# Four 64x64 products in the quarters of TensorE's array in place of one 128x128 product, for one small stage of a long kernel

**Trace summary.** How to read it: one execution, slowest core, us unless ns; L and a number is a source line. 1 busy time by engine, 2 the same in 40 slices (tenths; PEclk the granted TensorE clock), 3 DMA queues, 4 the chain that set the end, 5 groups by cost and what they waited for, 6 DMA issues and landing times.

```text
span 702.1 us, 11676 instructions
## 1 busy us (share of the span) xinstructions
PE 692.4 (99%) x3574; PEld 607.2 (86%) x3574; DVE 455.5 (65%) x1072; ACT 308.4 (44%) x574; POOL 16.7 (2%) x25
## 2 busy tenths in 40 slices
PE   8999999999999999999999999999999999999997
PEld 8999999788888888888888888888888888888876
DVE  5621214777667766777686867676767676767657
ACT  5411214544444443545453535353636363535353
POOL 4100002100000000000000000000000000000000
PEclk9999999999999999999999999999999999999999
DMA  9400156577777787878787778787878787878893
GB/s 333 138 34 30 61 150 212 196 255 269 266 270 266 269 276 258 279 256 274 263 279 261 277 233 306 241 301 233 294 247 285 261 282 264 276 264 284 269 367 118
DMA packets 89519, 170.24 MB, mean 242 GB/s; under 512 B 9762, under 2 KB 14754, under 8 KB 89506
## 3 DMA queue, kind: packets, MB, share of 16 engines
q1 hardware_dynamic: 89218, 169.68, 71.5%
q10 hardware_dynamic: 288, 0.40, 0.3%
HBM read 161.66 MB, written 8.39 MB: 242 GB/s over the span
## 4 chain that ended last, share of the span: by engine, by line
PE 95%; DVE 2%; DMA 2%; issue 0%; ACT 0%; POOL 0%; DVEq 0%; POOLq 0%
PE d_base L970 23%; PE c L943 23%; PE d_m L977 15%; PE r L866 7%; PE r L920 7%; PE c L866 5%; PE r L909 4%; PE c L959 3%; PE d_base L866 2%; DMA mask_in<-in_mask 1%; PE c L957 1%; PE c L970 1%; PE r L977 1%; PE r L954 1%; DMA m_raw<-in_w 1%; DVE last_out L834 0%
## 5 line engine op out<-in xcount | busy, mean ns | idle before, releaser
L943 PE MATMUL c<-pv_hi,yt 128*128 128x448 f32 (+1 forms) x512 | 183.8, 387 | 0.0
L970 PE MATMUL d_base<-q_hi,x3t 128*128 128x512 f32 (+1 forms) x488 | 176.7, 393 | 0.0
L479 ACT ACTIVATE sign<-mask_in 128x1024 fp32r<-128x1024 int32 x124 | 129.1, 1055 | 72.9 <-DMA mask_in<-in_mask 72.7
L977 PE MATMUL d_m<-sign,x3t 128*128 128x512 f32 x480 | 141.7, 391 | 0.0
L498 ACT ACTIVATE x_raw<-x3b 32x128 f32<-32x128 f32 x248 | 76.1, 307 | 86.2 <-DVE x3b L671 43.9
L943 PEld LDWEIGHTS c<-pv_hi,yt 128*128 128x128 f32 x512 | 96.2, 188 | 19.4
L970 PEld LDWEIGHTS d_base<-q_hi,x3t 128*128 128x128 f32 x488 | 91.5, 188 | 18.3
L977 PEld LDWEIGHTS d_m<-sign,x3t 128*128 128x128 f32 x480 | 90.1, 188 | 18.1
L642 DVE TENSOR_SCALAR sign<-mask_in 128x1024 fp32r<-128x1024 int32 x124 | 84.2, 691 | 29.5 <-DMA mask_in<-in_mask 27.6
L943 PE MATMUL c<-pv_lo,yt 128*128 128x512 f32 (+1 forms) x256 | 97.3, 380 | 0.0
L970 PE MATMUL d_base<-q_lo,x3t 128*128 128x512 f32 (+1 forms) x244 | 95.5, 391 | 0.0
(11 more groups left out here) (143 smaller groups left out, 794.6 us busy)
## 6 DMA issues: line engine op xcount, KB each, us to landing
mask_in<-in_mask SPq DMA_DIRECT2D x248, 512.0 KB, 5.8
x_in<-in_x SPq DMA_DIRECT2D x16, 512.0 KB, 4.2
out_x<-out_sb SPq DMA_DIRECT2D x30, 256.0 KB, 3.8
q_raw<-in_w3t SPq DMA_DIRECT2D x8, 512.0 KB, 5.9
last_mask<-in_mask SPq DMA_DIRECT2D x8, 512.0 KB, 8.5
m_raw<-in_m2ext SPq DMA_DIRECT2D x7, 580.0 KB, 9.2
a_raw<-in_labelers SPq DMA_DIRECT2D x30, 128.0 KB, 2.7
m_raw<-in_w SPq DMA_DIRECT2D x6, 512.0 KB, 3.2
```

The source lines that it names most:

```text
L479: nc.scalar.activation(sign[:, s % RING, :, :], mask_in[:, s % RING, :, :], ACT.Copy, scale=2.0, bias=-1.0).then_inc(sign_odd, 1)
L943: ins = mm(c_ps[h][:, 0:n_cols], yt[:, k, a, :], b[:, k, cols], start=(k == 0 and n == 0), stop=False)
L970: ins = mm(ps, x3t_of(k, end, slice(a, a + 2)), b[:, k, cols], start=(k == 0 and n == 0), stop=(k == KT - 1 and n == 2))
L977: ins = mm(ps[:, :], x3t_of(k, end, slice(2 * b, 2 * b + 2)), signs[:, b, :], start=(k == 0), stop=(k == KT - 1))
```

**Timings so far.**

| | before |
|---|---|
| time, median of 3 runs | 707.99 us (703.92 to 710.06) |
| profiled execution: its own time, its span | 703.93 us, 702.1 us |
| PE busy | 692.4 us, 99% of the span |
| PE weight load busy | 607.2 us, 86% |
| VectorE, ScalarE busy | 455.5 us, 308.4 us |
| share of PE in the chain that ended last | 95% |
| of it, y's line (L909) | 4% |
| granted clock of TensorE, mean | 0.999 |
| mean busy share of the DMA engines in the loop | 0.7 to 0.8 |

**Computes.**

```python
x = x + x @ W0.T + 0.5 * (x @ labeler_A[itok_B_0_2]) @ lora_B.T         # L0, per batch low rank
x = x + einsum('bct,bcd->bdt', x, w1[itok_B_0_15])                          # L1: mixes the 64 rows of a batch
x = x + x @ W2.T + 2 * (gated experts of rank 16, top 2 of 8)           # L2
x = x + x @ W3.T + b + coeff[b] * (x @ (2 * mask[b] - 1))               # L3, mask 1024x1024 per batch
```

**Change tried.** Each of y's eight products per pair is cut into four of 64 rows by 64 features by 64 columns: two batches (row halves of the array, weights and data from partitions 0 to 63 or 64 to 127) and two halves of the 128 features (output partitions 0 to 63 or 64 to 127). The blocks of `g` off the diagonal, all zero, are no longer multiplied. Batch 0 writes the bank `r2`, batch 1 `r1`, each with all eight feature blocks. The writes to `yt` are then by batch and not by feature half: they have the same size, and read the same two banks. Both waits at the start now also count up a semaphore, `y_go`, that nothing waits for.

```diff
-        def y_half(yh):
-            return yt[:, 4 * yh:4 * yh + 4]
+        def y_cols(b):
+            return slice(TOK * b, TOK * b + TOK)
...
-            def y_hi(t, yh, ps):
-                act.wait_ge(y_done, 2 * t + yh + 1)
-                hi(y_half(yh)[:, :, 0, :], in4(ps)).then_inc(y_hi_ok, 1)
+            def y_hi(t, b, ps):
+                act.wait_ge(y_done, 2 * t + b + 1)
+                hi(yt[:, :, 0, y_cols(b)], in8(ps)).then_inc(y_hi_ok, 1)
...
-            def y_part(t, yh, ps):
-
-                if yh == 0:
-                    pe.wait_ge(x_ok, 16 * (t + 1))
-                    pe.wait_ge(g_ok, t + 1)
-                for k in range(4):
-                    n = P * (4 * yh + k)
-                    ins = mm(ps[:, P * k:P * k + P], x_in[:, n:n + P], g[:, :], start=True, stop=True)
-                ins.then_inc(y_done, 1)
+            def y_parts(t):
+
+                pe.wait_ge(x_ok, 16 * (t + 1)).then_inc(y_go, 1)
+                pe.wait_ge(g_ok, t + 1).then_inc(y_go, 1)
+                for k in range(KT):
+                    for f in range(0, P, TOK):
+                        for b, ps in enumerate((r2, r1)):
+                            rows = slice(TOK * b, TOK * b + TOK)
+                            ins = mm(ps[f:f + TOK, TOK * k:TOK * k + TOK], x_in[rows, P * k + f:P * k + f + TOK],
+                                     g[rows, rows], start=True, stop=True)
+                            if k == KT - 1 and f > 0:
+                                ins.then_inc(y_done, 1)
...
             def iteration(t, fill):
-                y_part(t, 0, r2)
-                y_part(t, 1, r1)
+                y_parts(t)
```

More of the change, by code:

```diff
@@ L195, in layers_kernel @@
         x_ok, g_in, g_ok = sem("x_ok"), sem("g_in"), sem("g_ok")
+        y_go = sem("y_go")
         y_done, y_hi_ok, y_lo_ok = sem("y_done"), sem("y_hi_ok"), sem("y_lo_ok")
@@ L245, in quadrant, with in8 @@
             return half_of(h, end, True)[BLK * j:BLK * j + BLK, :, 3 * (i // 2), at_c:at_c + BLK], src
-        def in4(ps):
-            return ps[:, :].rearrange("p (k n) -> p k n", k=4)
+        def in8(ps):
+            return ps[:, :].rearrange("p (k n) -> p k n", k=KT)
         def pair_a(tile):
@@ L629, in make_g, with y_lo @@
                 add_diag(g[:, :]).then_inc(g_ok, 1)
-            def y_lo(t, yh, ps):
-                dve.wait_ge(y_hi_ok, 2 * t + yh + 1)
-                lo(y_half(yh)[:, :, 1, :], in4(ps), y_half(yh)[:, :, 0, :]).then_inc(y_lo_ok, 1)
+            def y_lo(t, b, ps):
+                dve.wait_ge(y_hi_ok, 2 * t + b + 1)
+                lo(yt[:, :, 1, y_cols(b)], in8(ps), yt[:, :, 0, y_cols(b)]).then_inc(y_lo_ok, 1)
             dve.wait_ge(tables_ok, TABLES)
@@ L1080, in _ @@
                     pe.wait_ge(p_lo_ok, 3 * KT)
-                    y_part(0, 0, r2)
-                    y_part(0, 1, r1)
+                    y_parts(0)
             pe.wait_ge(b2_lo_ok, 1)
```

**Predicted.** The prediction took TensorE to bound the kernel: 13.6 us saved in y by quarters running side by side, less 5.4 us for changes of shape, leaves 8 us of gain, about 700 us, range 693 to 717 us.

**Effect.** The edit saved 0.98% of the run time.

The changed kernel takes 699.97 us (median of 10 runs, 697.35 to 702.09), the kernel before 705.22 us in 10 runs beside it (703.81 to 710.06). The ratio is 0.9902, with a 95% interval of 0.9879 to 0.9926: 0.7 to 1.2% faster. The medians are 5.2 us apart. The spans of the two profiled executions, each among the shortest of its kernel, are 702.1 and 695.5 us, 6.6 us apart.

What follows compares the result with a forecast made beforehand.

Steps and rivals of the forecast that it cites:

- TensorE is the limit: Whole loop: TensorE busy 99% of the span, chain of waits on it for 95%, so y's time moves the end almost one for one.
- the four quarters run side by side: In y: 64 small records take 16 steps of 0.053 us, 0.85 us in place of 1.70; 13.6 us less over 16 pairs.
- two changes of the array's shape: Entering and leaving y: emptying the array costs an estimated 0.17 us, twice a turn, 5.4 us in all.
- the slower outcome that the prediction named: In y: small records or their loads go one after another, y 3.4 us, kernel about 740 us; chance 0.23 for over 1% slower.
- The two terms of y's sum: Per pair at y: 1.70 us falls to 0.85 us, less two array emptyings of 0.17 us; 8 us gain over 16 pairs.
- a record's pace halves with its columns: In y: a record with half the streamed columns costs 0.053 us in place of 0.106 us.
- a way to lose: In y: weight loads may set the pace, since a 64-column record with full weights still takes 0.11 us; overlap between quarters unknown.
- The writes to yt don't matter: After y: low parts are done at 321.88 us, before their first reader at 323.69; both banks coming together costs at most 0.85 us.

**Why the prediction was right.**

The forecast was 700 us, 8 us less than before, by this sum: TensorE is the limit, so y's time counts one for one; the four quarters run side by side, which halves y from 1.70 to 0.85 us; two changes of the array's shape give 0.34 us of it back; and the writes to `yt` lie inside their slack. The time came out at 699.97 us, 0.7 to 1.2% less than the kernel before. That the figure of 700 us was met so closely is luck in part: the gain was 5.2 us between the medians, not 8. The forecast started from 708 us, the median of three runs, and the median of ten was 705.22 us.

**The main cause is that records of different quarters run side by side.** y's stage took 1.09 us in place of 1.70 us, and with the same 64 records in an order in which neighbours share a quarter it took 3.33 us and the kernel 732.52 us. That is the slower outcome that the prediction named (small records one after the other, y at 3.4 us), and it was the order of the loops that decided which of the two came. The Trainium skill says in "TensorEngine Tiling (Array Packing)", section Key Properties, that different tiles can load weights and multiply in parallel; the starts of the changed kernel, four in 0.060 us, agree.

**Both splits are needed.** With the batches split alone, y took 1.93 us and the kernel 710.91 us (0.4 to 0.9% slower than before), though half of the products were gone. With the features split alone y took 1.89 us and the kernel 711.68 us (0.6 to 1.0% slower). In the first, doubling the streamed columns of most records left y at 1.93 us, so it was not the streaming that held the pace. With the same rows and streamed columns but 64 weight columns, all in one quarter, the records came mostly 0.058 us apart, where those of a row half were 0.112 us apart, which leaves the load of 128 weight columns. In the second, the loads are of 64 columns, but each record streams 128, and a pair still took 0.110 us. Only with both halved does the pace fall to 0.06 us. The Trainium skill says in "TensorE: Matmul & The Clock Gate", section LDWEIGHTS (loading the stationary operand), that a load's time goes with its columns and not with its rows. The load records agree: 192 ns for 128 rows by 128 columns, 188 ns for 64 by 128, 137 ns for 128 by 64 and 135 ns for 64 by 64. The prediction took it that a record's pace halves with its columns, and had the weight load only as a way to lose: it did not say that leaving out the zeros is worth nothing without the split of the features.

**The two terms of y's sum held.** The prediction took 0.106 us per record of before, the stage's time divided by 16, and half of it after; from start to start the records were 0.112 us apart before, and four quarters 0.060 us. Over 16 that is 0.83 us less, where the forecast had 0.85. The changes of shape cost 0.33 us in a turn, where the forecast had 0.34: 0.09 us on entering y, 0.02 us between the next two records, and 0.22 us on leaving, of which 0.09 us are a short end that y had before and lost. The sum is 0.50 us per pair, 8.0 us in all. With the batches split alone the pace was that of before, 0.112 us, and the same three places cost 0.34 us. The forecast had put it down to the array emptying twice, at 0.17 us each; the measured cost lies for the most part on leaving. The delay into y is one of shape and not of the two waits that now count: with the counting alone on the kernel before, the step stayed at 0.20 us and the kernel took 707.72 us, inside the range of the kernel before (705.08 to 707.83). The Trainium skill says in "TensorEngine Tiling (Array Packing)", section Key Properties, that a change of mode drains the engine; the extra 0.09 us on entering y and 0.22 us on leaving it agree.

**"The writes to yt don't matter" missed a second wait at the same place.** y's low parts are indeed done in time. But v's first product also waits for the bank that it overwrites, until VectorE has transposed the pair before out of it, and that stands behind y's low parts in VectorE's queue. Before, it was done 0.2 to 1.5 us ahead of v. The shorter y brought v 0.60 us nearer, and in five of 15 turns it now waits, each time starting 0.24 us after the transposition ends. About 1.7 us of the 8.0 us went this way and 0.3 us more in the product behind, which leaves 6.0 us; the spans differ by 6.6 us, and the 0.6 us between them, gained in work that the change leaves alone, stay unexplained. The wait is read from the traces: the run that was to test it, with v moved one step later in TensorE's stream, made larger waits of its own (868.22 us). With the batches split, with their columns doubled, with the features split and with one quarter after the other, y took 1.89 us or more and v was held up in no turn, which fits.

**What to carry to other kernels.**

Splitting a small product into tiles of the array pays only if all that paces a record shrinks: here the split by rows or by features alone lost 0.4 to 1.0%, and both together gained 0.7 to 1.2%. Count the price of entering and leaving the other shape, 0.33 us per visit here, against what the stage can gain. Write the loops so that neighbours in the stream use different tiles; the same records in the other order cost 33 us more than the changed kernel. And when a stage in one engine's stream gets shorter, list every wait of the next products that depend on another engine, not only the one on the stage's own result.

**What the hardware showed that was not expected.**

Records of the 64x64 tiles, with a weight load each, started 0.015 us apart on average, about seven times as often as full records of the same type (0.112 us). A visit to another shape cost TensorE 0.33 us with the 64x64 tiles and 0.34 us with the row halves, beyond the pace that the records had from start to start. The step into y was 0.29 or 0.30 us in all three shapes against 0.20 us without a change of shape, the first two records after it 0.34 us apart against 0.32 us, and the rest arose on leaving. In the kernel before, y's first weight load starts at 317.14 us, 0.20 us ahead of its first product; in the changed kernel both start at 315.78 us.
